# Layer normalisation of the keys' input in three pieces, first loads on a second queue, value projections as a chain of their own, in a two-layer cross-attention kernel on eight cores

## The chip, the cores and the metric

The kernel runs on one Trainium2 chip, on 8 cores at once. The cores do not talk to each other: each computes its own rows of the output. The metric is the time of one execution on the device in microseconds, that of the slowest core.

## What is computed

A decoder layer and a second attention layer, for x (2, 1024, 256) and a context ctx (2, 154, 256), 16 heads of 16. Cut to what matters:

```python
h = ln(x);  q, k, v = h @ sa_wq, h @ sa_wk, h @ sa_wv        # self-attention, causal, with rope on q and k
x = x + softmax(rope(q) / 4 @ rope(k).T + mask) @ v @ sa_wo
h = ln(x);  q = h @ ca_wq;  k, v = ctx @ ca_wk, ctx @ ca_wv  # cross-attention, rope on q and k
x = x + softmax(rope(q) / 4 @ rope(k).T) @ v @ ca_wo
x = x + gelu(ln(x) @ fc1) @ fc2                              # first MLP
q = x @ l1_wq;  k, v = ctx @ l1_wk, ctx @ l1_wv              # second layer: attention to ctx, causal, no rope
x = x + softmax(q / 4 @ k.T + mask) @ v
h = ln(x);  out = h * g + b + gelu(h @ l1w1) @ l1w2          # last MLP
```

## The kernel before

Four cores share a batch of 1024 tokens. Each owns 256 query rows, every fourth token, as two tiles of 128 (t = 0 and 1), and computes keys and values of the self-attention for all 1024 tokens, since these need only the first normalisation. Scores are made in bf16 from three parts per number: a float is split in a first part, the rest's first part and the rest (`first`, `half`), and SP copies the parts by DMAs, six per unit, into KA and KC (keys of self-attention and of the context) and into Q (`place`). Row maxima of the scores are found in a pass of their own (`max`, reduced on VectorE), negated (`neg`), put into Q as two more rows (`row`, copied by ScalarE), and the scores are then made again, transposed, with the maximum already subtracted, for the exponential on ScalarE (`exp`) and the product with the values (`pv`).

All of this is written as steps such as `("max", "sa", 0, 0, 0)`. `threads()` lists the steps of nine chains in their own order: `s` and `r` bring in keys and queries, `c` the context, `l` loads, `m` and `n` the maxima of tiles 0 and 1, `a` and `b` the rest of tiles 0 and 1. `PLAN` is a table that merges the chains: `s3` means the next three steps of chain `s`, `*12` means 12 dummy matmuls on TensorE. `build` walks the merged list once per engine, so that every engine has its part of the steps in that order and waits by semaphores; nothing is reordered on the chip. A dummy (L538, `add_zeros`) multiplies zeros with 256 columns of ones into an accumulator that has no unread result: it adds nothing to the result and keeps TensorE at work where the plan sees a gap.

The entrance, where the change begins: the keys' input xkey (1024 x 256 as 8 tiles of 128 rows) comes in three DMAs on SP's queue, two quarters of the first half with the identity `idf` between them, and the second half as SP's tenth (L473, L475, L482). `stats` on VectorE takes one half at a time: statistics, variance (L948, L951, L956), then a wait for GpSimd's inverse root (L1161), three small steps that refine it (L960 to L962) and the scaling (L967), which for the second half is done by ScalarE (`LN_ACT`, L1045). TensorE warms up on 18 matmuls of ones as soon as `idf` is in (L573), transposes (`tr`, L582), and ScalarE copies the transposed tile with gain and bias into `hkey` (L1076). From `hkey` come the key projection of each half (`("k", 0)`, `("k", 1)`, L605), the query projections (`("sa", t)`, L634), the value projections (`v`, four of 256 tokens each, L645). `ctxk` and `ctxv` are key and value projections from the context, 0 for the cross-attention and 1 for the last attention (L634, L666 and L669). A projection of keys or queries is rotated on VectorE (L869 to L876, L913 to L919) and split on VectorE, ScalarE and GpSimd.

Three PSUM banks (`ps_work`) serve maxima, projections and transposes in turn, three (`ps_exp`) the exponentials and the MLP's first matmul, and one (`ps_o`) each tile's accumulator.

## Time and profile before

| | |
|---|---|
| three runs | 195.32, 195.82, 197.04 us, median 195.82 |
| the profiled execution | 196.45 us, span of its slowest core (core 5) 194.7 us |
| spans of the eight cores | 191.8 to 194.7 us |
| busy, share of the span | TensorE 92%, VectorE 60%, ScalarE 43%, GpSimd 15% |
| chain that ended last | TensorE 62%, VectorE 12%, DMA 7%, SP's issuing 6%, ScalarE 4% |

TensorE's 92% include the 140 dummies (21.1 us busy) and the 18 warm-up matmuls (7.0 us), so it does not say how much of the span is needed work. The span runs from the first to the last instruction of a core; the execution's time has a little around it. The chain is followed back from the last instruction to what released each step, so it names what was waited for, and where an engine's own list is what binds it names that engine.

### The profile page before, as it was taken

The page shows a single profiled execution, that of the slowest core. Times are in us where ns is not written, and L with a number is a line of the kernel's source. Part 1 is how long each engine was busy: PE and PEld are TensorE (multiplying, and loading weights), DVE is VectorE, ACT ScalarE, POOL GpSimd, SP SyncE. Part 2 cuts the span into 40 slices and gives each one's busy share as a digit, 9 for nine tenths or more (in the row PEclk, how much of TensorE's full clock was granted, in tenths as well). Part 3 has the DMA queues.
Part 4 walks back from the last instruction along what each step waited for, and adds up shares of the span by engine and source line. Part 5 has one row for each costly group of instructions (what it writes and reads, how often), then busy time and mean ns, then how long its engine had stood idle before and what let it go on. Part 6 is the DMA issues. An engine that isn't in the chain of part 4 may idle for free.

```text
span 194.7 us, 4562 instructions; the slowest of 8 cores (191.8 to 194.7 us)
## 1 busy us (share of the span) xinstructions
PE 179.7 (92%) x1749; PEld 112.2 (58%) x1749; DVE 116.1 (60%) x328; ACT 84.1 (43%) x161; POOL 30.1 (15%) x45
## 2 busy tenths in 40 slices
PE   2979999999999999999999699799999999989994
PEld 0354774665555666566677457447457676645473
DVE  2487999799999799952537355116043737554030
ACT  3044241335676554677562116820331457844110
POOL 1242295624230100000010001002000000034000
PEclk9999999999999999999999957999999999999999
DMA  5965289593927500373000370002316145000000
GB/s 117 249 221 166 84 210 197 149 239 78 253 78 172 91 2 3 83 146 75 3 0 18 74 206 2 3 0 63 98 47 138 34 82 193 0 3 0 0 27 27
DMA packets 14725, 17.67 MB, mean 91 GB/s; under 512 B 1692, under 2 KB 9964, under 8 KB 14700
## 3 DMA queue, kind: packets, MB, share of 16 engines
q1 hardware_dynamic: 14704, 17.38, 36.0%
q8 instruction: 14, 0.23, 0.5%
q14 instruction: 7, 0.06, 0.1%
HBM read 10.60 MB, written 0.26 MB: 56 GB/s over the span
## 4 chain that ended last, share of the span: by engine, by line
PE 62%; DVE 12%; DMA 7%; SPq 6%; issue 6%; ACT 4%; POOL 2%; DVEq 0%; POOLq 0%; ACTq 0%
PE ps_exp L797 8%; PE ps_o L828 8%; PE ps_o L771 7%; PE ps_exp L736 6%; PE ps_work L684 6%; DMA xkey<-in_xk 4%; PE ps_work L698 4%; SPq L508 4%; PE ps_o L538 4%; PE ps_work L686 3%; PE ps_work L655 3%; PE ps_work L634 3%; PE ps_work L645 2%; PE ps_work L814 2%; DVE hid L871 2%
## 5 line engine op out<-in xcount | busy, mean ns | idle before, releaser
L1103 ACT ACTIVATE probs<-ps_exp 128x512 f32<-128x512 f32 (+1 forms) x60 | 33.5, 570 | 16.4 <-PE ps_exp L736 7.9
L1161 POOL TENSOR_TENSOR inverse_root<-variance_and_eps,minus_half 128x1 f32<-128x1 f32 (+1 forms) x8 | 5.4, 671 | 110.5 <-DVE variance_and_eps L956 110.5
L981 DVE CUSTOM_DVE_ANT_0 ps_work<-ps_work,mask_wide 128x512 f32<-128x512 f32 x32 | 21.6, 710 | 0.7
L987 DVE TENSOR_REDUCE mcol<-ps_work 128x3 f32<-128x462 f32 (+1 forms) x24 | 13.8, 583 | 13.1 <-PE ps_work L686 11.4
L538 PE MATMUL ps_o<-ones,zeros 128*128 128x256 bf16 x140 | 21.1, 279 | 0.0
L684 PE MATMUL ps_work<-KA,Q_sa 96*128 96x512 bf16 x48 | 17.2, 385 | 0.3 <-DVE mcol L981 0.2
L797 PE MATMUL ps_exp<-w_up,hT_ln 128*128 128x512 f32 x32 | 15.9, 618 | 0.0
L771 PE MATMUL ps_o<-probs,V 128*17 128x128 f32 (+3 forms) x384 | 15.5, 251 | 0.0
L538 PEld LDWEIGHTS ps_o<-ones,zeros 128*128 128x128 bf16 x140 | 13.3, 100 | 3.7 <-issue 1.0
L736 PE MATMUL ps_exp<-Q_sa,KA 98*128 98x128 bf16 (+3 forms) x192 | 15.1, 206 | 0.0
L828 PE MATMUL ps_o<-w_down,hid 128*128 128x256 f32 x64 | 15.0, 386 | 0.0
L736 PEld LDWEIGHTS ps_exp<-Q_sa,KA 98*128 98x128 bf16 x192 | 11.1, 97 | 5.7 <-issue 3.4
L1117 ACT ACTIVATE hid<-ps_exp 128x512 f32<-128x512 f32 x8 | 4.8, 598 | 19.4 <-PE ps_exp L797 19.4
L828 PEld LDWEIGHTS ps_o<-w_down,hid 128*128 128x128 f32 x64 | 11.8, 190 | 1.9
L1109 ACT ACTIVATE Q_sa<-ps_work 2x512 bf16<-2x512 f32 x16 | 9.3, 589 | 7.4 <-PE ps_work L698 7.1
L1024 DVE COPY hid<-ps_work 128x512 f32<-128x512 f32 x8 | 5.5, 691 | 11.3 <-PE ps_work L814 11.3
L983 DVE TENSOR_REDUCE mlow<-ps_work 128x1 f32<-128x512 f32 x16 | 10.5, 684 | 0.7 <-PE ps_work L684 0.5
L698 PE MATMUL ps_work<-idb,mneg 128*2 128x128 bf16 x96 | 9.6, 225 | 1.3 <-DVE mneg L1001 1.1
L573 PE MATMUL ps_work<-ones 128*128 128x512 bf16 x18 | 7.0, 575 | 3.7 <-DMA idf<-in_ident 3.7
L771 PEld LDWEIGHTS ps_o<-probs,V 128*17 128x17 f32 x384 | 6.3, 96 | 6.7 <-issue 3.7
L698 PEld LDWEIGHTS ps_work<-idb,mneg 128*2 128x2 bf16 x96 | 5.4, 84 | 5.8 <-issue 5.0
L797 PEld LDWEIGHTS ps_exp<-w_up,hT_ln 128*128 128x128 f32 x32 | 5.4, 189 | 5.7 <-issue 5.7
(140 smaller groups left out, 302.0 us busy)
## 6 DMA issues: line engine op xcount, KB each, us to landing
KA<-part SPq DMA_DIRECT2D x12, 256.0 KB, 4.6
Q_sa<-parts SPq DMA_DIRECT2D x24, 64.0 KB, 2.2
w_up<-in_fc SPq DMA_DIRECT2D x2, 512.0 KB, 6.7
w_down<-in_fc SPq DMA_DIRECT2D x2, 512.0 KB, 7.2
w_down<-in_l1w SPq DMA_DIRECT2D x2, 512.0 KB, 5.3
w_up<-in_l1w SPq DMA_DIRECT2D x2, 512.0 KB, 6.1
KC<-parts SPq DMA_DIRECT2D x12, 80.0 KB, 2.6
Q_ca<-parts SPq DMA_DIRECT2D x12, 64.0 KB, 2.0
```

What stands on the lines that cost most here:

```text
L538: pe.matmul(dst[:, 0:CH // 2], zeros[:, :], ones3[:, 0:P].unsqueeze(1).to_broadcast([P, 2, P]), start=False, stop=True, skip_group_check=True)
L684: mm = pe.matmul(dst[:, :], q, head_of(KA[:, :, half], hh)[0:SROW, :], start=True, stop=True)
L698: mm = pe.matmul(dst[SROW:SROW + 2, h * P:(h + 1) * P], mneg[:, neg_nth[s[1:]], h, :], idb[:, :], start=(h == 0), stop=True, skip_group_ch ...
L736: mm = pe.matmul(dst[:, at + h * w:at + (h + 1) * w], kk, head_of(Q[att, t], hh)[:, P - w:P], start=(at + h == 0), stop=True, skip_group_c ...
L771: mm = pe.matmul(ps_o[t][p0:p0 + HD + 1, (hg + 1) * P - w:(hg + 1) * P], v, probs[:, slot, at + h * w:at + (h + 1) * w], start=(u == 0 and ...
L797: mm = pe.matmul(dst[:, :], hT["ln"][:, t, c, :], w_up[l][:, c, j * CH:(j + 1) * CH], start=False, stop=(c == KT - 1), skip_group_check=True)
L828: mm = pe.matmul(ps_o[i][:, 0:E], hid_of(t, j)[:, (c * n + q) * P:(c * n + q + 1) * P], w_down[l][:, m, :], start=False, stop=(m == NM - 1 ...
L981: ins = dve.tensor_tensor_reduce(src[:, :], src[:, :], mask_wide[:, :], 1.0, NEG, ALU.add, ALU.max, dst)
L983: ins = dve.tensor_reduce(dst, src[:, :], AX.X, ALU.max)
L987: dve.tensor_reduce(mcol[:, t, n % 2, heads[0]:heads[-1] + 1], view, AX.X, ALU.max).then_inc(free(s), 1)
L1103: act.activation(probs[:, n % NPROB, 0:w], bank(s)[:, 0:w], ACT.Exp, scale=SCALE).then_inc(free(s), 1)
L1109: act.activation(dst, bank(s)[SROW:SROW + 2, :].rearrange("p (h n) -> p h n", h=HG), ACT.Copy).then_inc(free(s), 1)
```

## The change

Keys' input is normalised in three pieces, tiles 0 and 1, 2 and 3, and 4 to 7, each with its own semaphore (`KEY_TILES`). `stats` is cut in two steps, `stats` (statistics and variance) and `norm` (behind GpSimd's inverse root), for every normalisation, so that other steps of VectorE can stand between them. The identity, the bias rows and the columns are loaded by ScalarE's queue, ahead of its table load. The second half of xkey becomes SP's fourth DMA, ahead of the tables of cosines and sines. The second transpose's copy into `hkey` is done by VectorE (`TR_DVE`). The warm-up has 10 matmuls. The bias rows are split on GpSimd behind the second piece's inverse root. The four value projections leave chains `s` and `r` and become a chain `v`, and `PLAN` is a new table throughout, with 118 dummies where there were 140.

```diff
-WARM_START = 18
+WARM_START = 10
-LN_ACT = ("stats", "ln1", 1)
+TR_DVE = (("tr", "ln1", 1),)
+LN_ACT = ("norm", "ln1", 2)
+KEY_TILES = ((0, 2), (2, 4), (4, 8))
...
-        "s": [("stats", "ln1", 0), ("warm", WARM_START), ("tr", "ln1", 0), ("tr", "ln1", 1)]
-             + project(("k", 0), [("proj", ("sa", 0), 0), ("first", ("sa", 0), 0)]) + [("place", ("sa", 0))]
-             + [("v", 0), ("v", 1)],
-        "r": [("stats", "ln1", 1), ("tr", "ln1", 2), ("tr", "ln1", 3)] + project(("sa", 1)) + project(("k", 1))
-             + [("v", 2), ("v", 3)],
+        "s": [("stats", "ln1", 0), ("stats", "ln1", 1), ("norm", "ln1", 0), ("norm", "ln1", 1), ("warm", WARM_START),
+              ("tr", "ln1", 0), ("tr", "ln1", 1)]
+             + project(("k", 0), [("proj", ("sa", 0), 0), ("first", ("sa", 0), 0)]) + [("place", ("sa", 0))],
+        "r": [("stats", "ln1", 2), ("norm", "ln1", 2), ("tr", "ln1", 2), ("tr", "ln1", 3)] + project(("sa", 1)) + project(("k", 1)),
+        "v": [("v", i) for i in range(2 * NCH)],
...
-s3 *1 s1 r1 *12 s2 c1 s2 *4 r1 c1 *2 s4 *13 r1 s2 c1 s1 *11 r4 c2 r3 c1 s1 *6 m1 *8 m2 r1 l1 m2 *3 m1 *12 m3 *2 m1
+s5 *4 s1 *7 s1 r1 *9 s1 r1 s2 v1 s1 v1 *8 r1 s5 r1 *11 r1 s1 l1 r6 v1 r1 c1 m1 *4 m4 c1 *3 v1 n1 m1 *3 m2 *3 m1 a1
...
-            sp.dma_start(xkey[:, 0:half, :], tiles(xk)[:, 0:half, :]).then_inc(s_xkey[0], 16)
-            sp.dma_start(idf[:, :], ident).then_inc(s_ident, 16)
-            sp.dma_start(xkey[:, half:2 * half, :], tiles(xk)[:, half:2 * half, :]).then_inc(s_xkey[0], 16)
-            sp.dma_start(col[:, :], cols).then_inc(s_cols, 16)
+            keys_input(0)
+            keys_input(1)
             sp.dma_start(w_sq["sa_wk"][:, :, :], sq["sa_wk"]).then_inc(s_w["sa_wk"], 16)
-            sp.dma_start(brow[:, :], rows).then_inc(s_rows, 16)
+            keys_input(2)
...
-                elif k == "stats":
+                elif k in ("stats", "norm"):
...
-                    if what == "ln1":
-                        dve.wait_ge(s_xkey[c], 16 * (2 - c))
...
+                    if k == "stats":
...
+                        dve.tensor_scalar(base[:, z, 0:nt], mv[:, z, 0:nt, 1], EPS, None, ALU.add).then_inc(s_mv, 1)
+                        link(dve.tensor_scalar(v, mv[:, z, 0:nt, 1], EPS, -0.5, ALU.add, ALU.mult))
+                        continue
                     dve.wait_ge(s_root, z + 1)
...
+                elif s in TR_DVE:
...
+                        ins = dve.tensor_scalar(hkey[:, f, 2 * g * P:(2 * g + 2) * P], bank(s)[:, f * 2 * P:(f + 1) * 2 * P],
+                                                c0("ln1_g", f), c0("ln1_b", f), ALU.mult, ALU.add)
...
+            act.dma_start(idf[:, :], ident).then_inc(s_ident, 16)
+            act.dma_start(brow[:, :], rows).then_inc(s_rows, 16)
+            act.dma_start(col[:, :], cols).then_inc(s_cols, 16)
...
+                    if s == ("stats", "ln1", 1):
+                        pool.wait_ge(s_rows, 16)
```

The table of numbers changes every engine's list. On TensorE, in the entrance, from the first key projection (`hkey,w_sa_wk`; `hkey,w_sa_wq` are queries, `w_sa_wv,hkey` values, `cT` the context, `idf,xkey` transposes, `ones,zeros` dummies) this stood before:

```order
L605 MATMUL ps_work<-hkey,w_sa_wk 128x512 x4
L538 MATMUL ps_o<-ones,zeros 128x256 x4
L582 MATMUL ps_work<-idf,xkey 128x128 x4
L538 MATMUL ps_o<-ones,zeros 128x256 x2
L557 MATMUL ps_work<-ones,bias 128x128
L634 MATMUL ps_work<-hkey,w_sa_wq 128x128 x2
...
L538 MATMUL ps_o<-ones,zeros 128x256 x13
L582 MATMUL ps_work<-idf,xkey 128x128 x4
L552 MATMUL ps_work<-bias,ones 128x256 x2
L645 MATMUL ps_work<-w_sa_wv,hkey 128x256 x4
L538 MATMUL ps_o<-ones,zeros 128x256 x11
```

and this now:

```order
L606 MATMUL ps_work<-hkey,w_sa_wk 128x512 x4
L553 MATMUL ps_work<-bias,ones 128x256 x2
L646 MATMUL ps_work<-w_sa_wv,hkey 128x256 x4
...
L539 MATMUL ps_o<-ones,zeros 128x256 x8
L583 MATMUL ps_work<-idf,xkey 128x128 x4
L558 MATMUL ps_work<-ones,bias 128x128
L635 MATMUL ps_work<-hkey,w_sa_wq 128x128 x2
...
L583 MATMUL ps_work<-idf,xkey 128x128 x4
L539 MATMUL ps_o<-ones,zeros 128x256 x11
```

Two value projections moved in front of the third transpose and the first queries. Behind these rows come, in both, the second query projection and the second half's keys; then the context's keys and one value projection before, and one value projection now, and the first score.

On TensorE in the cross-attention of tile 1 (`idb,mneg` puts a row of negated maxima into the queries, `Q_ca,KC` under `ps_exp` is an exponential's score, `probs,VA` a product with values, `idf,xn` the transpose ahead of the MLP, `w_up,hT_ln` its first matmul) this stood before:

```order
L698 MATMUL ps_work<-idb,mneg 2x128 x4
L736 MATMUL ps_exp<-Q_ca,KC 128x128 x4
L771 MATMUL ps_o<-probs,VA 17x128 x4
L538 MATMUL ps_o<-ones,zeros 128x256 x2
L736 MATMUL ps_exp<-Q_ca,KC 128x128 x4
L771 MATMUL ps_o<-probs,VA 17x128 x4
L719 MATMUL ps_exp<-Q_ca,KC 32x128 x16
L597 MATMUL ps_work<-idf,xn 128x128 x2
L771 MATMUL ps_o<-probs,VA 17x128 x8
L758 MATMUL ps_o<-probs,VB 17x128 x16
L794 MATMUL ps_exp<-bias,ones 128x512
L797 MATMUL ps_exp<-w_up,hT_ln 128x512 x2
```

and this now:

```order
L699 MATMUL ps_work<-idb,mneg 2x128 x4
L553 MATMUL ps_work<-bias,ones 128x256 x2
L667 MATMUL ps_work<-w_up,cT 128x256 x2
L670 MATMUL ps_work<-w_up,cT 128x256 x2
L772 MATMUL ps_o<-probs,VA 17x128 x4
L737 MATMUL ps_exp<-Q_ca,KC 128x128 x4
L772 MATMUL ps_o<-probs,VA 17x128 x4
L720 MATMUL ps_exp<-Q_ca,KC 32x128 x16
L772 MATMUL ps_o<-probs,VA 17x128 x8
L598 MATMUL ps_work<-idf,xn 128x128 x2
L759 MATMUL ps_o<-probs,VB 17x128 x16
L795 MATMUL ps_exp<-bias,ones 128x512
```

The last attention's value projection from the context (`w_up,cT`), which stood among that attention's maxima, now stands behind the last row of the cross-attention, and the third exponential stands ahead of that row.

## Rows read from the trace of the kernel before

**Rows 1.** Spans and granted clock by core: the fastest and the slowest.

```profile
core 1: 191.8 us, clock 1.000
core 5: 194.7 us, clock 0.982
```

**Rows 2.** Timeline, TensorE in the entrance: start us, us, instructions [idle before, releaser].

```profile
3.72 6.99 PE L573 MATMUL ps_work<-ones 128*128 128x512 bf16 x18 [3.72 <-DMA idf<-in_ident]
...
14.40 3.67 PE L605 MATMUL ps_work<-hkey,w_sa_wk 128*128 128x512 f32 x8
...
20.98 1.58 PE L538 MATMUL ps_o<-ones,zeros 128*128 128x256 bf16 x13
...
23.76 1.99 PE L645 MATMUL ps_work<-w_sa_wv,hkey 128*128 128x256 f32 x8
...
32.19 0.81 PE L634 MATMUL ps_work<-cT,w_up 128*128 128x160 f32 x4
...
36.65 0.38 PE L684 MATMUL ps_work<-KA,Q_sa 96*128 96x512 bf16 x1
```

**Rows 3.** Timeline, SP's issuing of DMAs in the entrance.

```profile
1.25 0.45 SPq L474 DMA_DIRECT2D idf<-in_ident  x1
...
1.74 0.43 SPq L475 DMA_DIRECT2D xkey<-in_xk  x1
...
24.01 4.46 SPq L508 DMA_DIRECT2D KA<-part  x6
28.51 4.47 SPq L508 DMA_DIRECT2D Q_sa<-parts  x6
```

**Rows 4.** Chain of waits: start us, us, what; the last step ahead of the scores.

```profile
32.40 2.70 DMA Q_sa<-parts
```

**Rows 5.** Busy time in a stretch of self-attention: stretch, us, then each engine, TensorE's granted clock, DMA.

```profile
45.00:55.00 10.00, 10.00 (x135) 5.72 (x138) 9.41 (x27) 6.61 (x13) 3.96 (x4) 1.00 0.57 144
```

**Rows 6.** Timeline, VectorE's first normalisation.

```profile
6.26 1.41 DVE L948 BATCH_NORM_STATS2 st<-xkey 128x6 f32<-128x256 f32 x4 [3.66 <-DMA xkey<-in_xk]
...
9.52 0.16 DVE L960 TENSOR_TENSOR nw<-inverse_root 128x4 f32<-128x4 f32 x1 [1.17 <-POOL inverse_root L1161]
...
10.20 2.29 DVE L967 TENSOR_SCALAR xkey<-xkey,mv,nw 128x256 f32<-128x256 f32 x4
```

**Rows 7.** Timeline, VectorE in self-attention.

```profile
37.82 0.68 DVE L981 CUSTOM_DVE_ANT_0 ps_work<-ps_work,mask_wide 128x512 f32<-128x512 f32 x1
...
68.08 0.16 DVE L960 TENSOR_TENSOR nw<-inverse_root 128x1 f32<-128x1 f32 x1 [0.70 <-POOL inverse_root L1161]
...
75.33 0.42 DVE L913 TENSOR_TENSOR rots<-ps_work,cosT 128x256 f32<-128x256 f32 x1
```

**Rows 8.** Timeline of core 1, TensorE in the cross-attention of tile 1.

```profile
110.46 0.36 PE L686 MATMUL ps_work<-KC,Q_ca 96*128 96x154 bf16 x3 [1.54 <-DMA Q_ca<-parts]
...
117.36 0.38 PE L698 MATMUL ps_work<-idb,mneg 128*2 128x128 bf16 x4
...
122.65 0.37 PE L794 MATMUL ps_exp<-bias,ones 3*128 3x512 bf16 x1 [0.84 <-ACT hT_ln L1076]
```

**Rows 9.** Timeline of core 5, all engines in the last attention.

```profile
153.54 4.05 SPq L508 DMA_DIRECT2D Q_sa<-parts  x6
...
157.97 0.88 ACT L1092 ACTIVATE VB<-ps_work 26x64 f32<-26x64 f32 x4
...
160.39 0.37 PE L686 MATMUL ps_work<-KC,Q_sa 96*128 96x154 bf16 x3
```

**Rows 10.** Timeline of core 5, TensorE in the cross-attention of tile 1.

```profile
110.99 0.36 PE L686 MATMUL ps_work<-KC,Q_ca 96*128 96x154 bf16 x3 [1.73 <-DMA Q_ca<-parts]
...
125.58 0.37 PE L794 MATMUL ps_exp<-bias,ones 3*128 3x512 bf16 x1 [0.88 <-ACT hT_ln L1076]
```

**Rows 11.** Busy time in a stretch of core 5, columns as in rows 5.

```profile
114.00:117.00 3.00, 3.00 (x17) 1.54 (x16) 1.40 (x4) 0.59 (x1) 0.00 (x0) 0.50 0.63 202
```

**Rows 12.** Timeline, TensorE's weight loads at the end of the warm-up.

```profile
9.67 0.54 PEld L573 LDWEIGHTS ps_work<-ones 128*128 128x128 bf16 x3 [0.28 <-issue]
```

More of the change, by code:

```diff
@@ L271, in build @@
     norms = {s[1:]: i for i, s in enumerate(s for s in ORDER if s[0] == "stats")}
-    tiles_of = {s[1:]: (CH // P if s[1] == "ln1" else 1) for s in ORDER if s[0] == "stats"}
+    tiles_of = {s[1:]: (KEY_TILES[s[2]][1] - KEY_TILES[s[2]][0] if s[1] == "ln1" else 1) for s in ORDER if s[0] == "stats"}
     xn_before, n_xn = {}, 0
-    for s in norms:
+    for s in (s[1:] for s in ORDER if s[0] == "norm"):
         xn_before[s] = n_xn
-        n_xn += 2 if s[0] == "ln1" else 1
+        n_xn += tiles_of[s] // 2 if s[0] == "ln1" else 1
     item = {}
@@ L350, in build @@
         ps_o = [ctx.enter_context(nc.psum_tensor(f"ps_o{t}", [P, 512], F32)) for t in range(NT)]
-        s_xkey = [sem(f"xkey_in{c}") for c in range(NCH)]
+        s_xkey = [sem(f"xkey_in{c}") for c in range(len(KEY_TILES))]
         s_x, s_ident, s_cols = sem("x_in"), sem("ident_in"), sem("cols_in")
@@ L481, in _ @@
             sp.dma_start(w_sq["sa_wq"][:, :, :], sq["sa_wq"]).then_inc(s_w["sa_wq"], 16)
-            sp.dma_start(xkey[:, 2 * half:, :], tiles(xk)[:, 2 * half:, :]).then_inc(s_xkey[1], 16)
             sp.dma_start(mask_wide[:, :], maskw).then_inc(s_masks, 16)
@@ L578, in _ @@
                     if what == "ln1":
-                        pe.wait_ge(s_xn, xn_before[what, g // 2] + g % 2 + 1)
+                        pe.wait_ge(s_xn, xn_before[what, min(g, 2)] + 1 + max(g - 2, 0))
                         for f in range(KT):
@@ L1001, in _ @@
                     dve.scalar_tensor_tensor(lo, m, -1.0, hi, ALU.mult, ALU.subtract).then_inc(s_neg, 1)
+                elif s in TR_DVE:
+                    g = s[2]
+                    dve.wait_ge(s_cols, 16)
+                    after_ready(dve, s)
+                    for f in range(KT):
+                        ins = dve.tensor_scalar(hkey[:, f, 2 * g * P:(2 * g + 2) * P], bank(s)[:, f * 2 * P:(f + 1) * 2 * P],
+                                                c0("ln1_g", f), c0("ln1_b", f), ALU.mult, ALU.add)
+                    ins.then_inc(free(s), 1)
                 elif k == "turn":
@@ L1043, in _ @@
                     for t in range(nt):
-                        row = xkey[:, nt + t, :]
+                        row = xkey[:, KEY_TILES[s[2]][0] + t, :]
                         ins = act.activation(row, row, ACT.Identity, bias=nw[:, z, 1, t:t + 1], scale=nw[:, z, 0, t:t + 1])
@@ L1062, in _ @@
                     act.activation(piece(part_of(unit, 1), unit, f), piece(rot_of(unit), unit, f), ACT.Copy).then_inc(s_part[unit][1], 1)
-                elif k == "tr":
+                elif k == "tr" and s not in TR_DVE:
                     _, what, g = s
@@ L1136, in _ @@
                 k = s[0]
-                if s == ("tr", "ln1", 0):
-                    pool.wait_ge(s_rows, 16)
-                    for i in range(3):
-                        pool.tensor_copy(bpart[:, i, :], brow[:, :]).then_inc(s_bpart, 1)
-                        pool.wait_ge(s_bpart, i + 1)
-                        if i < 2:
-                            link(pool.tensor_tensor(brow[:, :], brow[:, :], bpart[:, i, :], ALU.subtract))
-                elif s == ("place", ("sa", 0)):
+                if s == ("place", ("sa", 0)):
                     pool.wait_ge(s_masks, 32)
@@ L1162, in _ @@
                     pool.wait_ge(s_root, z + 1)
+                    if s == ("stats", "ln1", 1):
+                        pool.wait_ge(s_rows, 16)
+                        for i in range(3):
+                            pool.tensor_copy(bpart[:, i, :], brow[:, :]).then_inc(s_bpart, 1)
+                            pool.wait_ge(s_bpart, i + 1)
+                            if i < 2:
+                                link(pool.tensor_tensor(brow[:, :], brow[:, :], bpart[:, i, :], ALU.subtract))
                 elif k == "first" and s[1] in SPREAD:
```

45 lines of the change are left out of this document (22 added, 23 removed).

## The prediction

> **What bounds the kernel now.** I read spans and clock by core first, then the busy time in stretches, the chain of waits, and last the timeline of the three places at which the change moves something. The slowest core is 2.9 us behind the fastest and shows a lower mean clock [rows 1]; I come back to that. The profiled execution took 196.45 us for a span of 194.7, so 1.75 us lie around the span; the median of the runs is 195.82, that is 0.63 less. The sum is made against 196.45 and the forecast is 0.63 lower.
>
> The first 36.65 us are an entrance: TensorE's first self-attention score stands there [rows 2]. In it two chains run side by side. One is keys: normalise, transpose, project, rotate, split in three bf16 parts, copy into the key buffer by six DMAs, and the same for the queries by six more [rows 3]; the last of those lands at 35.10 [rows 4]. The other is TensorE's own list: from its first key projection at 14.40 to the first score it does 22.25 us of work, 36 dummy matmuls among it. Behind the entrance comes self-attention, where TensorE was busy for all of 45 to 55 us and VectorE for 9.41 of those 10 [rows 5]: both count there.
>
> **The change part by part.** *Start of the entrance.* Before, VectorE starts its statistics at 6.26, when both quarters of the keys' first half are in, does four tiles, waits 1.17 us for GpSimd's inverse root, and scales four tiles in 2.29 us [rows 6]; the key projection follows at 14.40. Now it works in two pieces, and while GpSimd works for one it takes the statistics of the other. The second quarter was issued at 1.74 and used from 6.26 [rows 3, 6], 4.52 later; now it is SP's second DMA, at about 1.25. I take its landing as 5.8, that issue slot and no more. From there: two statistics 0.7, two aggregations 0.2, two small instructions 0.25, twice three chained small ones 0.64, twice two scalings 1.15 (half of 2.29), the transpose 0.66, and VectorE's own copy of it with gain and bias, two instructions of 128x256 from PSUM at 0.42 (the query rotation's first [rows 7] has that size): 6.2, with six semaphore gaps of about 0.1 6.8. The first key projection is then at 12.6, **1.8 us earlier**. Bounds: 2.7 if the quarter lands as soon behind its issue as the identity did (1.25 to 3.72 [rows 2, 3]) and the first piece's statistics, ready at 4.9, are what it queues behind; 1.3 if it lands no earlier than now.
>
> On that price a rule speaks against the change. The rows show 4.52 us from issue to use for a quarter. The Trainium skill, "DMA: Bandwidth & Descriptors", section "Issuing engines are not separate DMA queues", says that DMAs begun by different engines run on the same 16 DMA engines and interleave, so that a second issuing engine saves only the time of issuing. By it the identity, the bias rows and the columns on ScalarE's queue still share the engines with the keys' input, and the saving is the slot of 0.5 us; if they did not, the quarter would come sooner and the sum would be up to 0.9 lower.
>
> ScalarE's three issues (0.45 each, as SP's [rows 3]) stand ahead of its table load, whose product is first wanted after 9 us: 0. The identity still releases the warm-up at about 3.7. The bias rows are split on GpSimd behind two small inverse roots; their first user is now the value projection at about 16.3 (12.6 + 3.67 [rows 2]): covered, and late by what GpSimd is late if not.
>
> *TensorE's list in the entrance.* Both key projections, both query projections and two transposes stay. Dummies fall from 36 to 19, 17 at 0.12 (13 in 1.58 [rows 2]): 2.0 less. One more value projection stands there, 1.99 [rows 2] and its bias pair, 2.3 more; the context's key projection leaves, twice four matmuls of 0.81 [rows 2] and bias, 1.8 less. Together 1.5 less; I give 0.4 back for waits that the dummies used to fill: the second half's transposes wait for ScalarE's scaling, which VectorE releases about 1 us later than before, its statistics now standing behind the first half's. First score: 36.65 - 1.8 - 1.5 + 0.4, about 33.8, **2.85 us earlier**. What is late next is the queries' DMA. SP's first six issues start as long behind the key projection as before, 9.6, at 22.2 instead of 24.01, and its twelve take as long, so the last lands at about 33.3, half a microsecond before TensorE asks. The queries' projection moves behind two value projections, so VectorE, done with keys at about 22, gets it at about 24: covered while SP still issues keys; where that cover is gone, each microsecond is one on the path.
>
> *Self-attention.* TensorE has a value projection less (2.3), the context's more (1.8) and 10 dummies fewer (1.2): 1.7 less. VectorE's first masked maximum, 1.17 behind the first score [rows 2, 7], no longer stands behind the context's rotation; it does that later, three instructions of about 0.5, and saves one wait of 0.70 for GpSimd [rows 7]. The rotation of the cross-attention's queries, from 75.33 on [rows 7], moves behind the last maximum. I take **1.3 us earlier**, between 0 (VectorE's list binds throughout) and 1.7 (TensorE's does).
>
> *Cross-attention of tile 1.* Up to its first score the steps are the same, with 5 dummies fewer and an exponential more: 0. Behind it the last attention's value projection of the context moves in. On core 1, whose clock stayed up, the last row of negated maxima is at 117.36, 6.9 us after the first score, and the MLP's first matmul 5.3 later, at 122.65 [rows 8], behind three exponentials, a table load and ScalarE's copy. Now TensorE does that projection (2.3, as long as the other value projection) between that row and the fourth exponential, and ScalarE five copies for it (four in 0.88 [rows 9], one of 0.4) ahead of the fourth. From the row: projection until 2.5, the copies until 3.8, two exponentials of 0.55 until 4.9, where the table load used to start at 3.0. **1.8 us later**, between 0.5 (the copies alone, partly hidden) and 2.3 (the projection whole).
>
> *Last attention.* It loses those 2.3 us on TensorE. But its second tile waits for the copy of its queries: six issues begin at 153.54 and take 4.05, and the first score stands at 160.39, 2.8 behind the last issue's end [rows 9], where 2.1 was enough for the last copy of the entrance (32.98 to 35.10 [rows 3, 4]). Only about that difference can go: **0.5 us earlier**, between 0 and 2.3. *End.* In the last MLP both down projections of tile 0 now stand before the ups of tile 1, so that the last flip waits for its gelu alone: **0.2 us later**, between 0 and 0.7. Splitting the other normalisations moves a wait behind other work: 0. Of SP's loads the context and its weights come later, but so does their user; the last MLP's first weights come some 40 us sooner: 0.
>
> Sum: -2.85 - 1.3 + 0 + 1.8 - 0.5 + 0.2 = -2.65. 196.45 - 2.65 = 193.8 for a profiled execution, and **193.2** on the median's scale.
>
> **The rivals.** *The clock drop of the cross-attention goes.* TensorE waits 1.54 us for the second tile's queries on core 1 [rows 8] and 1.73 on core 5 [rows 10]. On core 5 the granted clock then reads 0.50 from 114 to 117 us [rows 11], the 1.2 GHz level, and from first score to MLP it took 14.6 us [rows 10] against 12.2 on core 1 [rows 8]. With an exponential more ahead of it that wait shrinks a little; where the clock stays up the slowest core saves up to 2.4, of which 2.2 can count before the next core is slowest: 191.0.
>
> *The early part is eaten.* The loads do not do what the change says, keys' input lands no sooner, or VectorE's list binds in self-attention: of the first two terms 2.2 remain (1.3 + 1.5 - 0.4 - 0.2), against 1.5 lost later: 195.1.
>
> *A new clock drop ahead of the MLP.* With the projection moved TensorE idles about 2 us before the MLP's first matmul instead of 0.84 [rows 8]. If the clock falls there as it does behind the other wait, the TensorE-bound stretch that follows pays what core 5 paid, 2.4, or a little more: 196.0.
>
> *Slower: the entrance stays at 1.2 GHz.* The warm-up is cut from 18 to 10. On core 5 the first 14 of the 18 run at 0.43 each, the 1.2 GHz level (3.72 to 9.67 [rows 2, 12]), and only the rest faster. If with 10 the rise comes only behind the key and the first value projection, these take 6.0 us longer (3.67 [rows 2] + 2.3), which VectorE and SP wait for, and at the other end nothing gives it back: 193.2 + 6.0, 199.2. It decides from the point where the key projection runs slowly: that alone costs 3.7 and exceeds the gain. Against it: 20 dummies follow the ten, so TensorE has hardly a pause. The Trainium skill, "TensorE: Matmul & The Clock Gate", Part 1, states that the lower clock is the resting state and activity lifts it; the trace agrees, as this warm-up starts at 0.43.
>
> **How the numbers follow.** Chances: forecast 0.45 (192.0 to 194.4), drop gone 0.16, eaten 0.18, new drop 0.11, slow entrance 0.10. A measurement of this kernel can hardly tell less than 1% from no change, so the bounds are 193.86 and 197.78. Faster: 0.36 of the forecast's 0.45 and the drop's 0.16, 0.52. Same: 0.09, the eaten case's 0.18 and 0.09 of the new drop, 0.36. Slower: 0.10 and 0.02, 0.12. The range runs from 190.6 (the drop gone, first terms at their upper bounds) to 196.9 (the new drop, first terms at their lower ones); left out are the slow entrance and the tails.
>
> **What would show it.** In the profile after: statistics of two tiles before 5 us; first key projection near 12.6; the last query copy near 33.3 and the first score near 33.8, the copy not its releaser; cross-attention's second tile 3 to 5 us earlier; from its first score to the MLP 1.8 longer on an undisturbed core; the last attention little shorter. I am wrong if the first score comes later than 35, if the MLP starts less than 1 us earlier, or if the key projection's matmuls take twice their time.

## The result, and the profile after

The changed kernel is slower: 1.0123 times the kernel before, interval 1.0068 to 1.0178. The two executions that count took 198.23 and 198.87 us, those of the kernel before 194.79 to 197.04. The forecast was 193.2, its range ended at 196.9, and the time lies outside.

Ratios count only executions in which no core ran at a mean clock of about 0.85 and none stood far behind the others, so the profiled one of the changed kernel (203.03), like some experiments below, is read core by core. First its spans and mean granted clocks:

```profile
core 1: 192.0 us, clock 0.991
core 2: 189.3 us, clock 1.000
core 3: 193.1 us, clock 0.991
core 4: 201.2 us, clock 0.949
...
core 6: 194.6 us, clock 0.991
```

Core 2 is the one whose clock stayed up. It needed 189.3, where the fastest core of [rows 1] needed 191.8: 2.5 less, with a forecast of 2.65. Its TensorE timeline (start, us, instructions, idle before and releaser) to be read against [rows 2, 8]:

```profile
4.05 4.10 PE L574 MATMUL ps_work<-ones 128*128 128x512 bf16 x10 [4.05 <-DMA idf<-in_ident]
...
12.50 1.96 PE L606 MATMUL ps_work<-hkey,w_sa_wk 128*128 128x512 f32 x4 [0.27 <-DVE hkey L1007]
...
33.08 0.38 PE L685 MATMUL ps_work<-KA,Q_sa 96*128 96x512 bf16 x1 [0.54 <-issue]
...
35.26 0.61 PE L685 MATMUL ps_work<-KA,Q_sa 96*128 96x512 bf16 x2 [0.94 <-ACT V L1094]
...
106.01 0.56 PE L687 MATMUL ps_work<-KC,Q_ca 96*128 96x154 bf16 x6 [1.10 <-DMA Q_ca<-parts]
...
120.39 0.37 PE L795 MATMUL ps_exp<-bias,ones 3*128 3x512 bf16 x1 [1.00 <-ACT hT_ln L1087]
...
167.18 0.37 PE L795 MATMUL ps_exp<-bias,ones 3*128 3x512 bf16 x1
```

The work of the change is there: key projection at 12.50, first score at 33.08. What is new is the row at 35.26. TensorE stands still 0.94 us ahead of its third score, on all eight cores, behind waits of 0.2 to 0.7 us ahead of the first or the second. The third score wants the bank that holds a value projection, and ScalarE copies that late, because its list has the split of the rotated keys first. ScalarE on core 2:

```profile
34.09 0.63 ACT L1065 ACTIVATE part<-rot 128x512 bf16<-128x512 f32 x1 [2.25 <-POOL rot L1180]
...
34.62 0.58 ACT L1094 ACTIVATE V<-ps_work 128x512 f32<-128x512 f32 x1
```

ScalarE was idle for 2.25 us waiting for GpSimd's rotation while the finished projection (its matmuls end at 32.5) stood in the bank. What followed differs from core to core. Busy time in stretches, columns as in rows 5 (TensorE, its weight loads, VectorE, ScalarE, GpSimd, granted clock, DMA), core 2 first, then core 4:

```profile
33.00:36.00 3.00, 1.95 (x11) 0.92 (x11) 2.53 (x7) 1.11 (x2) 2.13 (x2) 1.00 0.63 180
36.00:39.00 3.00, 3.00 (x17) 2.03 (x15) 1.74 (x7) 1.16 (x2) 2.06 (x3) 1.00 0.82 132
```

```profile
33.00:36.00 3.00, 1.67 (x8) 0.72 (x9) 2.53 (x7) 1.11 (x2) 2.13 (x2) 0.98 0.54 152
36.00:39.00 3.00, 3.00 (x10) 1.77 (x9) 1.70 (x6) 0.63 (x1) 2.06 (x3) 0.50 0.81 146
39.00:42.00 3.00, 3.00 (x9) 1.78 (x8) 0.36 (x1) 0.60 (x1) 1.04 (x2) 0.50 0.99 281
```

On core 4 the granted clock went to 0.50, the 1.2 GHz level, as soon as the score was there, and TensorE did 10 instructions in the 3 us in which core 2 did 17. Cores 0, 1, 3 and 5 show the same, with 0.57 to 0.76 in that stretch. From the first score to the first score of the cross-attention core 2 took 53.7 us (33.08 to 86.79), and cores 0, 1, 3, 4 and 5 took 55.7 to 58.7. Not all of that is the fall: core 4 also waited 1.76 us ahead of that later score, and core 6, which had not fallen by then, took 55.7 with a wait of 1.80 in the same place.

Later there are more of these. Core 4 waited again for the queries of the second cross-attention tile (2.45 us) and fell again, for longer. From that score to its MLP, which started at 132.35, it took 19.8 us where the other seven took 14.4:

```profile
111.00:114.00 3.00, 1.31 (x14) 1.03 (x15) 1.00 (x2) 0.58 (x2) 0.00 (x0) 1.00 0.66 201
114.00:117.00 3.00, 2.75 (x20) 1.61 (x18) 2.32 (x7) 0.75 (x2) 0.79 (x1) 0.56 0.85 218
...
123.00:126.00 3.00, 3.00 (x11) 2.01 (x10) 0.89 (x4) 1.19 (x2) 0.04 (x1) 0.50 0.03 5
```

That wait itself grew on five cores. It was 1.5 to 2.1 us on all eight cores before; now it is 0.97 to 1.10 on cores 1, 2 and 7 and 2.2 to 3.0 on the others. Of these five only core 4 fell behind it; core 3 waited 3.02 us and did not. The difference lies in SP's issuing: the six issues of the copy (min/median/max ns, first and last start) on core 3, then on core 7:

```profile
L509 SPq DMA_DIRECT2D Q_ca<-parts x6: 557/584/1569, 102.5 to 105.6; - x6
```

```profile
L509 SPq DMA_DIRECT2D Q_ca<-parts x6: 558/583/586, 101.0 to 104.1; - x6
```

One of six took 1.57 us on core 3 and none above 0.59 on core 7. So it is on all eight: the longest issue was 1.00 to 1.67 us on the five late cores and 0.59 to 0.60 on the three others; in the kernel before it was under 0.61 on every core. Why an issue takes so long on some cores is not settled. Core 6 fell at 90 behind its wait of 1.80, and core 7 at 120, behind a wait of 1.00 ahead of the MLP.

One fall does not make the result. Cores 0, 1, 3 and 5 fell at the first scores alone and ended at 192.0 to 193.9, under the slowest core before (194.7). The six cores with one fall each show a mean clock of 0.991; core 4, with two, 0.949. In the two counted executions the slowest cores, at 196.5 and 197.1 us, show 0.983 and 0.965, so they ran at the low clock for longer than any core with a single fall in this profile.

### The profile page after: what moved, and what is told of

Its sections match the earlier page's. It is cut to its first block, busy times and chain, and to the rows that moved or that the text cites. A ratio compares the mean times of both kernels' runs of the same rounds, so it can differ in the third digit from the quotient of the medians.

```text
span 201.2 us, 4521 instructions; the slowest of 8 cores (189.3 to 201.2 us)
## 1 busy us (share of the span) xinstructions
PE 180.4 (90%) x1719; PEld 112.2 (56%) x1719; DVE 118.2 (59%) x335; ACT 82.3 (41%) x159; POOL 30.3 (15%) x46
## 4 chain that ended last, share of the span: by engine, by line
PE 61%; DVE 18%; issue 7%; ACT 5%; DMA 4%; SPq 2%; POOL 2%; DVEq 0%; POOLq 0%; ACTq 0%
PE ps_exp L798 8%; PE ps_o L829 7%; PE ps_o L772 5%; PE ps_exp L737 5%; PE ps_work L685 4%; PE ps_work L646 4%; PE ps_work L699 3%; PE ps_o L539 3%; PE ps_work L656 3%; PE ps_work L635 3%; DMA xkey<-in_xk 2%; DVE mcol L987 2%; PE ps_work L687 2%; PE ps_work L606 2%; SPq L509 2%
## 5 line engine op out<-in xcount | busy, mean ns | idle before, releaser
L1114 ACT ACTIVATE probs<-ps_exp 128x512 f32<-128x512 f32 (+1 forms) x60 | 33.2, 569 | 15.1 <-PE ps_exp L742 6.7
L1165 POOL TENSOR_TENSOR inverse_root<-variance_and_eps,minus_half 128x1 f32<-128x1 f32 (+2 forms) x9 | 5.7, 638 | 106.1 <-DVE variance_and_eps L955 106.1
L987 DVE TENSOR_REDUCE mcol<-ps_work 128x3 f32<-128x462 f32 (+1 forms) x24 | 13.7, 582 | 13.6 <-PE ps_work L687 12.9
L539 PE MATMUL ps_o<-ones,zeros 128*128 128x256 bf16 x118 | 19.5, 290 | 0.0
L829 PE MATMUL ps_o<-w_down,hid 128*128 128x256 f32 x64 | 14.9, 386 | 0.0
L539 PEld LDWEIGHTS ps_o<-ones,zeros 128*128 128x128 bf16 x118 | 11.7, 103 | 3.8 <-issue 1.5
L646 PE MATMUL ps_work<-w_sa_wv,hkey 128*128 128x256 f32 x32 | 9.8, 458 | 0.0
L1015 DVE RECIPROCAL rec<-ps_work 128x16 f32<-128x16 f32 x6 | 1.5, 254 | 13.8 <-PE ps_work L783 13.8
```

The lines of the kernel that those rows point to most:

```text
L539: pe.matmul(dst[:, 0:CH // 2], zeros[:, :], ones3[:, 0:P].unsqueeze(1).to_broadcast([P, 2, P]), start=False, stop=True, skip_group_check=True)
L646: mm = pe.matmul(dst[:, i * E:(i + 1) * E], hkey[:, j, tok:tok + P], w_sq["sa_wv"][:, j, :], start=False, stop=(j == KT - 1), skip_group_c ...
L829: mm = pe.matmul(ps_o[i][:, 0:E], hid_of(t, j)[:, (c * n + q) * P:(c * n + q + 1) * P], w_down[l][:, m, :], start=False, stop=(m == NM - 1 ...
L987: dve.tensor_reduce(mcol[:, t, n % 2, heads[0]:heads[-1] + 1], view, AX.X, ALU.max).then_inc(free(s), 1)
L1114: act.activation(probs[:, n % NPROB, 0:w], bank(s)[:, 0:w], ACT.Exp, scale=SCALE).then_inc(free(s), 1)
```

## The experiments

The first theory: each of these falls follows an idle stretch of TensorE that the new order opened or left, and whichever of eight cores falls most sets the time. Rivals: the shorter warm-up, or the load of the whole chip, brings the clock down; the early gain is not there; the moved projection costs too much.

**More dummies around the first scores.**

```diff
-c1 m1 *4 m4 c1
+c1 *5 m1 *8 m1 *8 m3 c1
```

> The changed kernel with more dummies on TensorE around its first four scores (5 ahead of the first, 8 instead of 4 ahead of the second, 8 ahead of the third, which waited 0.94 us for ScalarE's copy of V), nothing else changed. Theory: in the changed kernel TensorE stood still two or three times between 33 and 35.5 us, and behind that its granted clock fell to 0.50 on five of eight cores, which put some 2 us on the way from the first score to the cross-attention's first score; with the gaps filled no core shows a clock under 0.9 between 33 and 42 us, the cross-attention's first score stands within 1.5 us on all cores (86.5 to 88), and the time is about 196.5, level with the kernel before, since the waits for the cross-attention's queries stay. Rival (the shorter warm-up, or the whole chip's load, lowers the clock at that time, and the gaps have nothing to do with it): the clock still falls on four or more cores between 33 and 42 us, and the time stays at 198 to 199.

Measured: ratio 0.9922 (0.9887 to 0.9958), median of all ten executions 195.47. No core of the profiled one fell between 33 and 48 us. On core 0, in the stretch in which that core had shown 0.76:

```profile
33.00:36.00 3.00, 3.00 (x24) 2.05 (x23) 2.52 (x7) 1.12 (x2) 2.13 (x2) 1.00 0.65 188
36.00:39.00 3.00, 3.00 (x17) 2.02 (x16) 1.74 (x7) 0.91 (x2) 2.05 (x3) 1.00 0.88 147
```

Seventeen dummies, which add nothing to the result, turn the change from 1.2% slower into 0.8% faster. The cross-attention's first score stood at 86.6 to 89.0 on all cores, spread further than the 86.5 to 88 expected, since the entrance itself differs by 2 us between cores (first score 32.7 to 34.7). Five cores fell at 108 to 111, behind waits of 2.2 to 3.7 us for the queries; all eight had one issue of 1.1 to 1.6 us in the six.

**The long gap alone.**

```diff
-c1 m1 *4 m4 c1
+c1 m1 *4 m1 *8 m3 c1
```

> The changed kernel with 8 dummies ahead of the third score alone, where TensorE waited 0.94 us for ScalarE's copy of V on every core; the smaller waits ahead of the first two scores (0.2 to 0.7 each) stay. If the one long wait brings the clock down at 36 us, it falls there on no core and the time is that of fill_first, ratio to the kernel before 0.990 to 0.995. If the waits count together, it still falls on one to three cores: ratio 0.995 to 1.005. If those ahead of the first two do it, four or more cores fall, ratio 1.01.

In the profiled execution no core fell at 36 us, as under the first case; the ratio was 1.0002 (0.9941 to 1.0063), as under the second. Three cores fell at 108 to 111 us, the counted executions spread from 194.5 to 197.4, and two more took 198.96 and 199.05, with a core of 197.2 and 197.3 us at mean clocks of 0.974 and 0.965. So in the one execution that was profiled the smaller waits alone brought no fall at 36; whether they did in the others, which came out above fill_first, is not shown.

**The reverse, in the kernel before.** Two groups of dummies are taken out, so that TensorE waits there.

```diff
-*6 m1 *8 m2 r1 l1 m2 *3 m1 *12 m3
+*6 m1 m2 r1 l1 m2 *3 m1 m3
```

> The kernel before without two of its groups of dummies, the 8 between its first and second score and the 12 ahead of its first row of maxima (1.04 and 1.48 us in the profile); nothing else changed. VectorE's list is the same and sets the pace there, so the work itself should not move. Theory: TensorE then waits about 1 and 1.5 us between 37 and 42 us, as the changed kernel did, and its clock falls behind that on several cores, as it never did there in the kernel before; cross-attention's first score 1.5 to 2.5 us later on those cores, time 197.5 to 199. Rival (gaps do not bring the clock down; the fall of the changed kernel came from what else it runs at that time): no core under 0.9 between 37 and 48 us, time as before, 196 to 196.5.

Measured: 198.63 and 199.44, with 195.44 to 196.74 for the kernel before on the same chip, too few for an interval. Four of eight cores fell at 39 to 45 us, where no core of the kernel before falls. All eight had a wait of 1.46 to 1.74 us ahead of the row of maxima, and those that fell had another of 0.61 to 0.91 among the first scores, where the others had 0.17 to 0.56. Core 1's TensorE and then its stretch from 42:

```profile
37.71 1.10 PE L684 MATMUL ps_work<-KA,Q_sa 96*128 96x512 bf16 x3 [0.89 <-DVE swaps L915]
...
40.94 0.59 PE L698 MATMUL ps_work<-idb,mneg 128*2 128x128 bf16 x4 [1.46 <-issue]
```

```profile
42.00:45.00 3.00, 3.00 (x26) 2.00 (x24) 2.39 (x8) 1.24 (x4) 0.00 (x0) 0.50 0.99 231
```

Core 1 took 49.7 us from the first score to the cross-attention's (36.44 to 86.13), core 0, which had the dummies out too and did not fall, 47.2 (37.09 to 84.25). So gaps at this place bring falls in either kernel. The time is not the work of these falls alone: behind the wait for the second tile's queries all eight cores fell, four in the profile of the kernel before.

**The old warm-up.**

```diff
-WARM_START = 10
+WARM_START = 18
```

> The changed kernel with the warm-up of the kernel before, 18 matmuls instead of 10. Theory of the gaps: the eight more matmuls end by about 10.5 and delay the first transposes by 1 to 2 us, the clock at 36 us falls on as many cores as without them (four or more), time 198 to 200. Rival of the shorter warm-up: no fall at 36 us, cross-attention's first score at 86.5 to 89 on all cores, time about 196.5.

Ratio 1.0047 (1.0002 to 1.0091): no cure, but one core fell at 36 us where four were expected, with the same 0.93 to 0.94 us gap on all eight. One execution does not tell whether the warm-up matters to that fall or chance did it. It does matter to the entrance: the key projection stood at 12.7 to 14.9, median 13.6, where the changed kernel has 12.3 to 13.5, median 12.8. Over all profiled kernels with a gap of 0.9 us or more around the first scores, a core fell in 14 of 32 cases (changed kernel 5, after_act 4, warm_18 1, before_bare 4, of 8 each); over those without it, the cores that ran at 0.81 throughout left out, in 0 of 72. The gap makes a fall possible, not certain. The mean clocks of all executions, not the profiled ones alone, agree. One fall of 3 to 4 us leaves 0.991; of the cores above 0.94 these had 0.984 or less, falls at any place counted: 7 of 30 in the changed kernel, 20 of 94 here, 5 of 82 in fill_third, 3 of 80 in fill_first; 16 of 22 in before_bare, 12 of 66 in the kernel before that ran beside it.

**The second gap filled too.**

```diff
-b1 c1 a1 *8 n2 a1 l1
+b1 c1 a1 *20 n2 a1 l1
```

> The kernel of fill_first with 20 dummies instead of 8 ahead of the first score of the cross-attention's second tile, where TensorE waited 0.97 to 3.02 us for the copy of its queries. Theory: the clock falls behind a wait wherever it stands, so both the fall at 36 us and those at 110 to 127 us go, on nearly all cores; 12 dummies at 0.12 are 1.4 us, so a core whose queries come after 1.0 us starts 0.4 later; slowest core about 191.5, time about 193.5. Rival (the second fall is made by something else, such as the transfers under way, or the fill only moves the score later): no better than fill_first, 196.5 or more.

The falls at 108 to 127 went, but the time did not follow: ratio 0.9949 (0.9912 to 0.9986), no better than fill_first. The falls there had cost four of fill_first's cores 0.7 to 1.6 us each (15.1 to 16.0 from score to MLP instead of 14.4), less than the 2 expected; core 0, its slowest, had lost 5.4 (19.8), but that execution (198.18) is not in its ratio. The slowest of eight cores is also made by the entrance's spread; core 4 still fell, behind the wait ahead of the MLP.

**The same fill in the kernel before.**

```diff
-c1 a3 *7 a1 *6 n1 a1 n2 *2
+c1 a3 *7 a1 *18 n1 a1 n2 *2
```

> The kernel before, with 18 dummies instead of 6 ahead of the first score of the cross-attention's second tile, where TensorE waited 1.53 to 2.08 us on its eight cores and four of them then showed a clock under 0.9. Theory: the wait makes the clock fall; with it filled no core shows a clock under 0.9 between 108 and 122 us, the slowest span goes from 194.7 to about 192.3 and the time to about 193.5 (ratio to the kernel before about 0.988). Rival (the fall has another cause): four cores still fall, time within 0.3% of the kernel before.

No core fell at 108 to 122 and the ratio was 0.9953 (0.9916 to 0.9991): less than half of what was expected. The wait was still 0.33 to 1.78 behind the dummies, and the slowest core of the profiled execution (core 7, 195.0 us) had fallen in the entrance instead, behind 2.99 us of idle TensorE at the end of the warm-up (mean clock 0.79 from 12 to 15 us). Filling keeps the clock up; it does not bring the queries.

**The queries issued by two engines.** On the base of fill_first, ScalarE issues two of the six copies, and one step of tile 0, ScalarE's copy of its sums, moves behind them in the plan.

```diff
-b2 a9 b1 c1 a1
+b2 a8 b1 a1 c1 a1
...
+                        if unit == ACT_PUTS and i == 1:
+                            continue
...
+                elif s == ("place", ACT_PUTS):
+                    unit = s[1]
+                    act.wait_ge(s_part[unit][1], pieces(unit))
+                    for g in range(NPROD)[QPART[1]]:
+                        act.dma_start(Q[unit][g:SROW:NPROD].rearrange("d h f n -> d h (f n)"),
+                                      part_of(unit, 1).rearrange("p f n -> p (f n)")).then_inc(s_put[unit], 16)
```

> The kernel of fill_first with two of the six DMAs that copy the second tile's cross-attention queries issued by ScalarE, ahead of its copy of the first tile's sums, instead of by SP. SP's six took 3.7 us from the first to the end of the last, 4.7 where one of them took 1.5 instead of 0.58. Theory: the wait ahead of the second tile's first score (2.1 to 3.7 us on all eight cores of fill_first) is issue time of that one queue; with two issues moved it shrinks by 1.2 to 2.2 us on every core, the clock then falls there on two cores or fewer, and the slowest core gains about 2: time 193.0 to 193.8. Rival (the copies are late because the parts or the transfers are): the last copy lands at the same time, wait as before, time as fill_first; or ScalarE's copy of the sums, pushed back 0.8 us, holds TensorE's transpose and takes the gain.

The one counted execution took 192.51. In the profiled one the six cores with a mean clock above 0.99 needed 188.3 to 190.8. Core 0, issuing and TensorE:

```profile
100.31 3.13 SPq L514 DMA_DIRECT2D Q_ca<-parts  x4
101.10 1.28 ACTq L1068 DMA_DIRECT2D Q_ca<-parts  x2
...
105.02 0.56 PE L692 MATMUL ps_work<-KC,Q_ca 96*128 96x154 bf16 x6 [0.34 <-DMA Q_ca<-parts]
```

The wait is 0.2 to 0.4, no core fell behind it, and the two tiles' first scores lie 18.4 to 18.6 us apart where fill_first had 20.3 to 21.7. The wait was issue time of one queue: single issues of 1.2 to 1.4 us are still there, on all six cores, but fewer stand in a row.

**ScalarE's first loads back on SP** (base fill_first).

```diff
-            act.dma_start(idf[:, :], ident).then_inc(s_ident, 16)
-            act.dma_start(brow[:, :], rows).then_inc(s_rows, 16)
-            act.dma_start(col[:, :], cols).then_inc(s_cols, 16)
...
             keys_input(0)
+            sp.dma_start(idf[:, :], ident).then_inc(s_ident, 16)
             keys_input(1)
+            sp.dma_start(col[:, :], cols).then_inc(s_cols, 16)
+            sp.dma_start(brow[:, :], rows).then_inc(s_rows, 16)
```

> The kernel of fill_first with the identity, the bias rows and the columns issued by SP instead of ScalarE (the identity second, columns and bias rows fourth and fifth), so that the second quarter of the keys' input is again SP's third DMA and the second half its seventh. If the second queue is what brought the first key projection forward by 1.8 us, it goes from 12.5 to about 13.5 to 14.3 and the first score 1 to 2 us later, time 1 us above fill_first. If the normalisation in pieces did it alone, the key projection stands within 0.5 us of the changed kernel's 12.5 to 12.8, and so does the rest: time as fill_first.

Its executions took 210.9 to 213.7 us and none counts. By rows, on core 2, whose clock was up through the entrance:

```profile
12.63 2.81 PE L609 MATMUL ps_work<-hkey,w_sa_wk 128*128 128x512 f32 x6 [0.27 <-DVE hkey L1010]
...
33.52 0.38 PE L688 MATMUL ps_work<-KA,Q_sa 96*128 96x512 bf16 x1
```

On eight cores the key projection stands at 12.0 to 13.8, in the changed kernel at 12.3 to 13.5; the second piece's statistics start at 5.4 to 7.1, there at 5.6 to 6.8. The second queue bought nothing; the pieces did it, together with the shorter warm-up (see warm_18).

**The value projection of the context put back** (base fill_both). The two loads behind it in its chain move with it; the two main lines of the plan:

```diff
-n2 b2 n1 *3 b1 a1 n1 c1 b1
+n2 b2 n1 *3 b1 a1 n1 b1
...
-m1 a1 m1 a1 m2
+m1 a1 m1 c1 a1 m2
```

> The kernel of fill_both with the last attention's value projection of the context put back where the kernel before has it, behind the maxima of the last attention's second group, and the loads that reuse its weights' buffer put back too. By the prediction's price the MLP of tile 0 starts 1.8 to 2.2 us earlier after the second tile's first score (12.2 to 12.6 instead of 14.4), and the last attention takes about 0.7 longer by what the changed kernel showed (2.3 if TensorE's list sets its end); time 1 us under fill_both, ratio to the kernel before about 0.989. Rival (those 2 us were beside other work, or come back whole in the last attention): the MLP 2 us earlier but the last MLP at the same time, ratio 0.995 as fill_both.

Core 0 of this kernel, then of fill_both: the second tile's first score, the first MLP, the last MLP.

```profile
107.63 0.56 PE L687 MATMUL ps_work<-KC,Q_ca 96*128 96x154 bf16 x6 [0.86 <-DMA Q_ca<-parts]
...
120.65 0.37 PE L795 MATMUL ps_exp<-bias,ones 3*128 3x512 bf16 x1 [1.16 <-ACT hT_ln L1087]
...
169.78 0.37 PE L795 MATMUL ps_exp<-bias,ones 3*128 3x512 bf16 x1
```

```profile
108.25 0.56 PE L687 MATMUL ps_work<-KC,Q_ca 96*128 96x154 bf16 x6 [1.29 <-DMA Q_ca<-parts]
...
122.63 0.37 PE L795 MATMUL ps_exp<-bias,ones 3*128 3x512 bf16 x1 [1.01 <-ACT hT_ln L1087]
...
169.43 0.37 PE L795 MATMUL ps_exp<-bias,ones 3*128 3x512 bf16 x1
```

From score to MLP 13.0 instead of 14.4, from there to the last MLP 49.1 instead of 46.8. Late costs 0.9 more than early: 1.4 won, 2.3 lost. The rival was nearer: the time comes back, and more than whole. Its one counted execution took 195.08, among fill_both's 193.73 to 196.12.

**Both causes apart, and all together.** after_act is the changed kernel with ScalarE's two issues and the step moved, but without the first dummies; before_act is the kernel before with the two issues and nothing moved; best is act_puts with 7 dummies ahead of the first MLP.

```diff
-a1 b2 a1 b1 a1 b1 a2
+a1 b2 *7 a1 b1 a1 b1 a2
```

> The changed kernel with the same two issues by ScalarE, but without the dummies around its first scores. Theory of two separate causes that add up: the fall at 36 us stays, on four or more cores, with cross-attention's first score 2 us later on these; the wait and the fall at 110 us go; slowest core about 2 us better than the changed kernel's and 2 us or more worse than act_puts: time 195 to 196.5. Rival (one cause, the late queries; the fall at 36 costs nothing by the end): time as act_puts, 192.5 to 193.5.

> The kernel before with two of the six copies of the second tile's cross-attention queries issued by ScalarE, nothing else. SP's six took 4.0 to 4.1 us there and TensorE waited 1.53 to 2.08. Theory: the wait shrinks to 0.5 or less on every core, no core's clock falls behind it, and the slowest core gains 1.3 for the wait and what the fall cost it: span 192 to 192.5, time 193.8 to 194.3, ratio 0.985 to 0.99. Rival (queries are later for another reason in this kernel): wait above 1 us, ratio above 0.995.

> The kernel of act_puts with 7 more dummies (0.84 us) ahead of the first matmul of tile 0's MLP, where TensorE waits 1.00 us for ScalarE's copy of the normalised rows and where the clock fell on single cores (at 120 us on core 1 of act_puts, core 4 of fill_both, core 7 of the changed kernel). Theory: with that gap filled no core falls between 115 and 130 us either, undisturbed cores stay at 188.3 to 189.4, and the time is 191.0 to 192.0, ratio to the kernel before 0.975 to 0.982. Rival: that fall has another cause, or the dummies hold the MLP up: 192.5 or more.

after_act: four cores fell at 36 us in the profiled execution (196.38), none at 110; cross-attention's first score came 55.3 to 57.3 us after the first score on these, 54.1 to 54.8 on the others. The ratio of 0.9815 (0.9763 to 0.9868) stands on two executions, 192.90 and 193.82, whose lowest mean clocks are 0.991 and 0.982; 196.38 and 197.01, whose slowest cores have 0.982 and 0.974, are not in it. So the falls at 36 come without the late queries, and the time swings by 4 us with who falls. act_puts differs from after_act by the first dummies alone: of the cores above 0.94, 8 of 46 had a mean clock of 0.984 or less in after_act and 0 of 40 in act_puts. before_act: 0.9819 (0.9772 to 0.9867), wait 0 to 0.56, no fall at 110, better than expected. best: 0.9778 (0.9736 to 0.9820), a granted clock of 1.00 on every core in each 3 us from 12 to 186. The ratio is as expected, but its four counted executions, 192.07 to 193.57, lie above the 191.0 to 192.0 expected and two of them in the rival's reach. That the last seven dummies gain time over act_puts (192.51) is not shown. The spans lie within 2 us:

```profile
core 1: 188.9 us, clock 1.000
...
core 7: 190.7 us, clock 1.000
```

The intervals of best and before_act overlap. What the change itself still adds, once the queries are issued by two engines, is not shown to be more than 0.

## Why the prediction was wrong

*The terms, on a core that kept its clock.* Core 2 after against core 1 before (forecast in brackets): key projection 1.9 us earlier (1.8), first score 3.65 (2.85), second cross-attention tile 4.45 (4.15), first MLP 2.26 (2.35), last MLP 2.98 (2.85), span 2.5 (2.65). The pieces of the normalisation and the order on TensorE came out near their prices, the entrance 0.8 better and self-attention 0.5 worse (0.8 for 1.3). The moved projection put 2.2 between the second tile's first score and the MLP for 1.8, and from there to the last MLP the change gained 0.7 for 0.5 (46.8 us on core 2, 47.5 on core 1). Put back alone, in ctxv_late, it won 1.4 in the first place and lost 2.3 in the second, the upper bound.

*The queue.* Loads on ScalarE were priced with the slot they free and no more, and the experiment shows not even that: the key projection did not move. The Trainium skill, "DMA: Bandwidth & Descriptors", section "Issuing engines are not separate DMA queues", says that two issuing engines share the same 16 DMA engines and save the time of issuing alone. The rows agree twice: where issuing was not what bound (the first loads), nothing came; where six issues of 0.58 in a row were the chain (act_puts), 1.9 us did.

*The step that failed* is the one on TensorE's list: 17 dummies fewer in the entrance and 10 fewer in self-attention were counted at 0.12 each as pure gain, with 0.4 given back for waits ahead of the first score, none behind it, and nothing for the clock. I had noted that VectorE was freed for its first maximum and did not ask when ScalarE would be. The same step counted the context's key projection, 1.8 us that leave the list ahead of the first score, as gain too. Without it the value projection in front of the first score ended at 32.5 on core 2; on core 1 before it had ended at 36.2. ScalarE's order is the same in both, first the split of the rotated keys with its 2.25 us of waiting for GpSimd, then the copy. On core 1 before:

```profile
35.18 0.63 ACT L1054 ACTIVATE part<-rot 128x512 bf16<-128x512 f32 x1 [2.25 <-POOL rot L1169]
36.28 0.60 ACT L1083 ACTIVATE V<-ps_work 128x512 f32<-128x512 f32 x1 [0.47 <-PE ps_work L645]
```

There the copy waited for the projection. Now the projection is 3.7 us earlier and the copy 1.7 (34.62), so that the projection waits in its bank. With fewer dummies in front that became 0.94 us of idle TensorE, and a clock at half on five of eight cores. Filling the waits at the first scores brought the change from 1.0123 to 0.9922; taking dummies out at the same place in the kernel before made four cores fall. The cores that fell there took 2.0 to 2.8 us longer than core 2 to the cross-attention's first score (core 4 5.0), up to 0.7 of it (core 4 1.8) a wait ahead of that score: a gain priced at 2.0 held that risk.

*The rivals.* The mechanism was among them, at the wrong place: a new clock drop was placed ahead of the MLP, priced 2.4 and given 0.11. It occurred there too (core 7; core 4 of fill_both), behind a wait of 1.00 where 2 were supposed, but mostly at the first scores. The one that had the old drop go away supposed a shrinking wait; it shrank on three cores, grew on five, and one core still fell, at a cost of 5.4 us. The slow warm-up did not happen: the key projection took the same time as before. The four dummies right behind the ten matmuls still ran slowly on some cores (1.06 us on core 3, 0.60 on core 2), the seven behind the first transposes on none (0.93).

*"Up to its first score the steps are the same, with 5 dummies fewer and an exponential more: 0."* On the five cores with a slow issue this term was some 1 us too little: the wait was 2.2 to 3.0 instead of 1.5 to 2.1, with one issue of 1.0 to 1.7 us in the six. This wait is where core 4, the slowest, fell a second time.

*The metric.* The sum was made for one core. The time is that of the slowest of eight, and an event that strikes each core with a chance near one half strikes one of eight nearly always, and one core twice at times. The range should have carried that: 193.2 + 2.4 + 2.4 is 198.0, close to what came. Nor do its ends follow from their own words: with both first terms at their lower bounds (0.5 and 1.3 less) the new drop gives 197.4 on 195.6, not 196.9, and with both at their upper ones (0.9 and 0.4 more) the drop gone gives 189.7, not 190.6. Only the second term was moved.

## What to carry to other kernels

Before dummies are taken out, ask of each one which wait it covers, on every engine that the next real matmul depends on, the one that empties the bank among them; what they are worth is not their own length but the slow clock that can follow without them. With eight cores a fall of the clock on any one counts as if it were on all, so a gap that was harmless on one core of one profile (cores 2, 6 and 7 here) is not harmless. Where a chain of copies is awaited, issue them from two engines: two of six issues moved to an idle engine took 1.8% off the kernel before, more than the change did with its gaps filled (0.8%).

## What the runs showed of the hardware

Idle TensorE of 0.94 us, with 0.2 to 0.7 close ahead of it, was enough for the granted clock to fall to 0.50, but not on every core that had it; waits of up to 3.02 us (changed kernel, core 3, ahead of the second tile's cross-attention) passed without a fall. The length of a wait alone does not tell, and what else decides stays open. The low clock began behind the wait, when TensorE was busy again (core 4: the third score at 35.53 ends it, 0.98 on average from 33 to 36, then 0.50). It lasted 3 to 7 us at the first scores and some 14 us on the same core from 114 on. And a single DMA issue on SP took 1.00 to 1.67 us instead of 0.58 on each of the five cores of the changed kernel whose queries were late, and on none of the other three, each time among the six of the same copy; on all eight cores of fill_first it was 1.1 to 1.6.
